# Attention stage: value, residual and projected rows moved in quarter and half tiles

## The diff under test

V of a batch (128 x 2048 float32, 1 MB) is loaded in four quarters of 256 KB in place of one transfer, and each quarter has its own semaphore. The quarters 0 and 1 are issued one and two slots after the even half has been multiplied with V, the quarters 2 and 3 one and two slots after the odd half. The residual rows `xb` (512 KB) are loaded in two halves, at lags -1 and 1 (the whole was at lag 1), and `x_mid` is stored in two halves (lags O_LAG + 4 and O_LAG + 6; the whole was at O_LAG + 6). The raw `lora_down` rows are taken four slots later, after odd halves. TensorE waits for two quarters ahead of each half, GpSimd for each half of `xb`.

```diff
--- before.py
+++ after.py
@@ -718,9 +718,9 @@
             norm = LayerNorm("c", st)
             s_first = [sem(f"s_first{i}") for i in range(GB)]
             s_neg = [sem(f"s_neg{i}") for i in range(KQ)]
-            s_v = [sem(f"s_v{i}") for i in range(2)]
-            s_xb = [sem(f"s_xb{i}") for i in range(2)]
-            s_x2st = [sem(f"s_x2st{i}") for i in range(2)]
+            s_v = [[sem(f"s_v{i}_{j}") for j in range(4)] for i in range(2)]
+            s_xb = [[sem(f"s_xb{i}_{j}") for j in range(2)] for i in range(2)]
+            s_x2st = [[sem(f"s_x2st{i}_{j}") for j in range(2)] for i in range(2)]
             s_dn = [sem(f"s_dn{i}") for i in range(2)]
             s_zero = [sem(f"s_zero{i}") for i in range(2)]
             (s_one, s_part, s_max, s_nhi, s_nlo, s_two, s_exp, s_pv, s_ev, s_o, s_sum, s_turn, s_inv, s_n, s_ohi, s_olo,
@@ -751,7 +751,7 @@
             def dn_at(s):
 
                 h = half_at(s, 2)
-                return h // 2 - 1 if h is not None and h % 2 == 0 and 0 <= h // 2 - 1 < KC else None
+                return h // 2 - 1 if h is not None and h % 2 and 0 <= h // 2 - 1 < KC else None
 
             @block.sync
             def _(sp):
@@ -763,10 +763,11 @@
                     if o:
                         load_kq(sp, o, k_in[o % KQ], q_in[o % KQ], s_kq[o % KQ])
 
-                def load_v(b):
+                def load_v(b, quarter):
                     if b >= 2:
-                        sp.wait_ge(s_pv, 2 * (b - 1))
-                    sp.dma_start(v_place[b % 2][:], v_pad[b * P:(b + 1) * P, :]).then_inc(s_v[b % 2], 16)
+                        sp.wait_ge(s_pv, 2 * (b - 2) + 1 + quarter // 2)
+                    cols = slice(quarter * HALF, (quarter + 1) * HALF)
+                    sp.dma_start(v_place[b % 2][:, cols], v_pad[b * P:(b + 1) * P, cols]).then_inc(s_v[b % 2][quarter], 16)
 
                 def place_max(o):
                     row = q_in[o % KQ]
@@ -775,14 +776,16 @@
                         sp.dma_start(row[STACK + i:STACK + i + 1].rearrange("r a p (b t) -> r (a p b) t", t=32).bitcast(F32),
                                      tile[o % NS][:].bitcast(F32)).then_inc(s_neg[o % KQ], 16)
 
-                def load_xb(b):
+                def load_xb(b, out):
+                    cols = slice(out * HALF, (out + 1) * HALF)
                     if b >= 2:
-                        sp.wait_ge(s_x2st[b % 2], 16 * (b // 2))
-                    sp.dma_start(xb[b % 2][:], x_t[b * P:(b + 1) * P, :]).then_inc(s_xb[b % 2], 16)
-
-                def store_x2(b):
-                    sp.wait_ge(s_x2, 2 * b + 2)
-                    sp.dma_start(x_mid[b * P:(b + 1) * P, :], xb[b % 2][:]).then_inc(s_x2st[b % 2], 16)
+                        sp.wait_ge(s_x2st[b % 2][out], 16 * (b // 2))
+                    sp.dma_start(xb[b % 2][:, cols], x_t[b * P:(b + 1) * P, cols]).then_inc(s_xb[b % 2][out], 16)
+
+                def store_x2(b, out):
+                    cols = slice(out * HALF, (out + 1) * HALF)
+                    sp.wait_ge(s_x2, 2 * b + out + 1)
+                    sp.dma_start(x_mid[b * P:(b + 1) * P, cols], xb[b % 2][:, cols]).then_inc(s_x2st[b % 2][out], 16)
 
                 def load_dn(n):
                     if n >= 2:
@@ -794,8 +797,8 @@
                         sp.wait_ge(s_pv, HALVES - 2)
                     if i == 2:
                         sp.wait_ge(s_dlo, KC)
-                        for j in range(2):
-                            sp.wait_ge(s_x2st[j], 2 * 16)
+                        for j in range(4):
+                            sp.wait_ge(s_x2st[j % 2][j // 2], 2 * 16)
                     sp.dma_start(first_y[i], x_mid[i * P:(i + 1) * P, :]).then_inc(s_first[i], 16)
 
                 for o in range(1, LAG):
@@ -807,18 +810,20 @@
                         load_oct(s + LAG)
                     if s == 0:
                         sp.dma_start(bo_row[:], bo.partition_broadcast(P)).then_inc(s_bo, 16)
-                        load_v(0)
-                    if s == 2:
-                        load_v(1)
-                    h = half_at(s, 1)
-                    if h is not None:
-                        if h % 2 and h // 2 + 2 < NB:
-                            load_v(h // 2 + 2)
-                        if h % 2:
-                            load_xb(h // 2)
-                    h = half_at(s, O_LAG + 6)
-                    if h is not None and h % 2:
-                        store_x2(h // 2)
+                    if 1 <= s < 9:
+                        load_v((s - 1) // 4, (s - 1) % 4)
+                    for quarter in range(4):
+                        h = half_at(s, 1 + quarter if quarter < 2 else quarter - 1)
+                        if h is not None and h % 2 == quarter // 2 and h // 2 + 2 < NB:
+                            load_v(h // 2 + 2, quarter)
+                    for out, lag in ((0, -1), (1, 1)):
+                        h = half_at(s, lag)
+                        if h is not None and h % 2:
+                            load_xb(h // 2, out)
+                    for out, lag in ((0, O_LAG + 4), (1, O_LAG + 6)):
+                        h = half_at(s, lag)
+                        if h is not None and h % 2:
+                            store_x2(h // 2, out)
                     if s == FIRST_V + 4 * (HALVES - 3) + 1:
                         for i in (2, 0, 1):
                             load_first(i)
@@ -831,8 +836,8 @@
                     n = dn_at(s + 6)
                     if n is not None:
                         load_dn(n)
-                for i in range(2):
-                    sp.wait_ge(s_x2st[i], 16 * (NB // 2))
+                for i in range(4):
+                    sp.wait_ge(s_x2st[i % 2][i // 2], 16 * (NB // 2))
 
             @block.tensor
             def _(pe):
@@ -867,8 +872,8 @@
                     if h is not None:
                         b = h // 2
                         pe.wait_ge(s_exp, 8 * h + 8)
-                        if h % 2 == 0:
-                            pe.wait_ge(s_v[b % 2], 16 * (b // 2 + 1))
+                        for quarter in (2 * (h % 2), 2 * (h % 2) + 1):
+                            pe.wait_ge(s_v[b % 2][quarter], 16 * (b // 2 + 1))
                         if h:
                             pe.wait_ge(s_ev, 4 * h)
                         for i in range(4):
@@ -999,7 +1004,7 @@
                     cols = slice(out * HALF, (out + 1) * HALF)
                     if out == 0:
                         pool.wait_ge(s_bog, 1)
-                        pool.wait_ge(s_xb[b % 2], 16 * (b // 2 + 1))
+                    pool.wait_ge(s_xb[b % 2][out], 16 * (b // 2 + 1))
                     pool.tensor_tensor(xb[b % 2][:, cols], xb[b % 2][:, cols], bo_row[:, cols], ALU.add).then_inc(s_xbo, 1)
 
                 for s in range(SLOTS):
```

## The program it belongs to

```python
def attention(q, k, v, Wq, bq, Wk, bk, Wv, bv, interference, amp, Wo, bo):
    def proj(x, W, bias):                       # 16 heads, dk = 16, 4 parts
        y = (x @ W.T + bias).reshape(b, s, H, dk, M)
        y = transpose(y, (0, 2, 1, 3, 4))
        return y + 0.1 * amp[0] * einsum('bhsdi,hij->bhsdj', y, interference)
    qh, kh, vh = proj(q, Wq, bq), proj(k, Wk, bk), proj(v, Wv, bv)
    scores = einsum('bhqdm,bhkdm->bhqkm', qh, kh) / sqrt(dk)
    out = einsum('bhqkm,bhkdm->bhqdm', softmax(scores, axis=3), vh)
    return transpose(out, (0, 2, 1, 3, 4)).reshape(b, s, dm) @ Wo.T + bo

def ffn(x, W_org, lora_down, lora_up, lora_keys, Wq):
    coeffs = softmax(x.mean(axis=1) @ Wq.T @ lora_keys.T / sqrt(128), axis=-1)
    h = einsum('bsi,eir->bser', x, lora_down)
    return x @ W_org.T + einsum('be,bser,ero->bso', coeffs, h, lora_up)

x = x + tanh(g_xattn[0]) * attention(layernorm(x), ctx, ctx, ...)
x = x + tanh(g_ffn[0]) * ffn(layernorm(x), ...)
```

## Where the time went without the edit

| what | before |
|---|---|
| median of 3 runs | 1533.59 us |
| the profiled execution, its own time | 1528.27 us |
| its span | 1525.4 us |
| TensorE busy, share of the span | 1399.2 us, 92% |
| attention stage, the stretch from 630 to 1100 us: TensorE busy | 403.08 of 470.00 us |
| in it, granted TensorE clock | 0.88 of full |
| in it, VectorE, ScalarE, GpSimd busy | 301.80, 246.36, 291.06 us |
| in it, mean busy share of the DMA engines, data moved | 0.60, 185 GB/s |

### Its profile

How to read it: one execution, slowest core, us unless ns; L and a number is a source line. 1 busy time by engine, 2 the same in 40 slices (tenths; PEclk the granted TensorE clock), 3 DMA queues, 4 the chain that set the end, 5 groups by cost and what they waited for, 6 DMA issues and landing times. The chain is left out here.

```text
span 1525.4 us, 22402 instructions
## 1 busy us (share of the span) xinstructions
PE 1399.2 (92%) x8464; PEld 1176.4 (77%) x8464; DVE 690.2 (45%) x1569; ACT 433.1 (28%) x800; POOL 308.4 (20%) x464
## 2 busy tenths in 40 slices
PE   7999999999999999478889989978868999999998
PEld 7887878878878888367777777767756888888887
DVE  5322131223654543566666667666576425333210
ACT  3311111011212222255555645545524001110100
POOL 0000000000000000146666666656720000000000
PEclk9999999999999999579989989998978999999999
DMA  6753635546467769755665765665461211211101
GB/s 199 209 160 131 145 138 137 153 131 166 159 167 180 173 162 259 200 162 180 208 186 180 216 189 179 193 192 169 142 244 46 84 69 55 84 42 70 55 28 55
DMA packets 178650, 224.89 MB, mean 147 GB/s; under 512 B 27120, under 2 KB 125424, under 8 KB 176496
## 3 DMA queue, kind: packets, MB, share of 16 engines
q1 hardware_dynamic: 178544, 223.47, 49.0%
HBM read 136.89 MB, written 85.46 MB: 146 GB/s over the span
## 5 line engine op out<-in xcount | busy, mean ns | idle before, releaser
L957 DVE TRANSPOSE_TENSOR_REDUCE part<-bank 128x16 f32<-128x512 f32 x256 | 166.1, 687 | 114.1 <-PE bank L862 113.4
L915 ACT ACTIVATE probT<-bank 128x512 f32<-128x512 f32 x256 | 139.7, 602 | 210.0 <-PE bank L893 209.9
L151 PE MATMUL bank<-place_a,w_hi 128*128 128x512 f32 x384 | 152.1, 396 | 7.9 <-DVE place_a L144 7.9
L495 DVE SCALAR_TENSOR_TENSOR stage_lo<-bank,bias_mixed,stage_hi 128x512 fp32r<-128x512 f32 x64 | 48.0, 751 | 240.1 <-ACT stage_hi L497 240.1
L152 PE MATMUL bank<-place_a,w_hi 128*128 128x512 f32 x384 | 150.2, 391 | 0.0
L153 PE MATMUL bank<-place_a,w_lo 128*128 128x512 f32 x384 | 150.1, 391 | 0.0
L990 POOL MEMSET q_in<- 98x1024 f32 x2 | 1.8, 951 | 616.7 <-POOLq L403 616.7
L497 ACT ACTIVATE stage_hi<-bank,bias_mixed 128x512 fp32r<-128x512 f32 x64 | 44.0, 688 | 268.1 <-PE bank L153 258.8
L847 PE MATMUL bank<-place_a,oT_hi 128*128 128x512 f32 x256 | 108.6, 424 | 2.3 <-ACT gated L906 1.5
L848 PE MATMUL bank<-place_c,oT_hi 128*128 128x512 f32 x256 | 107.2, 419 | 0.0
L849 PE MATMUL bank<-place_a,oT_lo 128*128 128x512 f32 x256 | 106.8, 417 | 0.0
(11 more groups left out here) (181 smaller groups left out, 2858.9 us busy)
## 6 DMA issues: line engine op xcount, KB each, us to landing
q_in<-q_rows SPq DMA_DIRECT2D x212, 100.0 KB
k_in<-k_rows SPq DMA_DIRECT2D x84, 196.0 KB
k_rows<-stage_hi SPq DMA_DIRECT2D x128, 128.0 KB, 2.5
v_pad<-v_out SPq DMA_DIRECT2D x32, 512.0 KB, 2.7
q_rows<-stage_hi SPq DMA_DIRECT2D x128, 128.0 KB, 2.5
v_place<-v_pad SPq DMA_DIRECT2D x16, 1024.0 KB, 7.7
v_place<-x_mid SPq DMA_DIRECT2D x30, 512.0 KB, 3.6
k_rows<-stage_lo SPq DMA_DIRECT2D x64, 128.0 KB, 2.5
```

The source lines that it names most:

```text
L151: nc.tensor.matmul(bank_ap, sh, mh, start=(i == 0), stop=False)
L495: lambda bank: nc.vector.scalar_tensor_tensor(out=lo[:], in0=bank[:], scalar=bias, in1=hi[:].bitcast(F32), op0=ALU.add, op1=ALU.subtract),
L915: act.activation(probT[o % NPT][:, i].rearrange("k a p q -> k (a p q)"), two_bank[i][:], ACT.Exp).then_inc(s_exp, 1)
L957: dve.tensor_reduce(part[at][:, :, 2 * i:2 * i + 2, :].rearrange("k a p b -> k a (p b)"), one_bank[i][:].rearrange("k (a b t) -> k a b t", ...
```

## On the chip

The kernel now needs 2.7% less time.

The changed kernel took 1489.08 us (median of 4 runs, 1485.93 to 1491.03) against 1530.73 us of the kernel before (4 runs, 1524.34 to 1536.25): ratio 0.9727, 95% interval 0.9681 to 0.9774, about 42 us less. The profiled execution took 1485.93 us and spans 1483.8 us, 41.6 us less than that of before.

What follows compares the result with a forecast made beforehand. The prediction took TensorE to bound the attention stage wherever DMA doesn't starve it. Holes 42 us plus clock 20 less give-back 3 made 59 us off, so 1475 us, between 1450 and 1508 us.

Steps and rivals of the forecast that it cites:

- The main mechanism: Attention stage: TensorE waits for the maximum's small transfer, late behind V and residual rows issued in one slot; 56.1 us.
- The bystander: GpSimd in the attention stage: its 43.6 us of waiting for the residual rows holds back the maxima it makes next.
- The holes: TensorE's waits for the maximum's small transfer, 56 us in 18 slots: 42 us of them were to go.
- a landing near 4 us: Small transfer of the maximum after the change: expected landing time, inside the slack of more than a slot.
- The clock: TensorE returns from holes at 1.2 GHz for 5.8 us; at most 40 us lost, half of it, 20 us, won back.
- The give-back: Stage packed closer: the same DMA work in less time adds waits for Q and K rows, 3 us in the sum.
- The way to slower: SyncE, issuing in order, blocked by extra waits ahead of small transfers: 16 us, 1550 us; slower by over 1%: chance 0.04.

## Review

### Why the prediction was right, and which of its sizes were off

Forecast were 1475 us (1450 to 1508) and faster; measured were 1489 us, 42 us less in place of 59. The main mechanism held, one step beside it was wrong, and one term of the sum was far too small.

**The cause.** The gain comes from no longer issuing 1 MB of V and 0.5 MB of residual rows in one slot ahead of the 4 KB transfer that carries the row maximum to the second product of K and Q. TensorE's waits for that transfer are called the holes here. With V alone spread over four slots the kernel took 1495.9 us, 34 of the 42 us, and the holes fell from 56.1 to 17.1 us. With the residual and projected rows alone spread it took 1521.5 us and the holes were 47.7 us; with both, 8.6 us. With the same quarters, halves and semaphores issued back to back in the old slots it took 1538.2 us against 1531.7, and the holes were 65.4 us. So the separate slots bring the gain, and the smaller pieces and their semaphores don't. Not separated is why the burst makes the small transfer late, by its place in SyncE's one queue or by the load on the DMA engines: no run issued the small transfer from another engine or in front of the large ones.

**The bystander.** The prediction named GpSimd's 43.6 us of waiting for the residual rows as something that holds back the next maxima. As a cause of the holes that step was wrong. With GpSimd's additions put two and three slots later that wait was zero, the holes stayed at 58.5 us, and the kernel took 1534.0 us, no gain. GpSimd then waited 61.0 us for the small transfer itself, which has to land before its tile is free: one wait was taken away and another was uncovered. In the changed kernel GpSimd waits 1.7 us for the small transfer and not at all for the residual rows. No term of the sum rested on this step.

**The holes.** 42 of the 56 us were forecast to go; 47.5 went. The forecast that a landing near 4 us is inside the slack held in the main: the small transfer into `q_in` lands in 3.8 us in the median, though the slowest small one still takes 7.8, and of the 56 us of holes 8.6 are left, the longest 2.9 us.

**The clock.** 20 us were forecast, measured were 11.5 us less of TensorE's busy time. The mechanism was right: the granted clock between 690 and 1050 us rose from 0.91 to 0.98, which is some 51 us less at 1.2 GHz (65 less 14) and worth up to half of that, 25 us. But rows of busy time also hold short stalls: between 690 and 1050 us, groups of four score products that take 0.73 to 0.75 us in place of 0.64 number 15 before and 65 after. At 0.1 us each that is an estimated 5 us of the difference; the rest was not taken apart.

**The give-back.** This term, what the stage gives back when it is packed closer, was mis-sized most: 3 us were forecast, as waits for Q and K rows. Those grew by 4.4 us, but a new wait came beside them. The projection of a batch waits for ScalarE's gate, its scaled copy of the batch before out of the bank, and that wait rose from 1.5 to 13.3 us: 4.4 + 11.8 = 16.2 us in all. The terms then are 47.5 + 11.5 - 16.2 = 43 us, against 41.6 between the two profiles. The step that failed was to see only DMA as what the closer stage would run into. With the 14 MB of V beyond the second batch left out, the waits for transfers fell by 11 us and the time stayed at 1487.6 us, as TensorE waited 30.8 us for ScalarE and VectorE in place of 20.8. So less DMA traffic buys no more time here; that the chain over ScalarE, VectorE and GpSimd is the next bound is argued from these waits and was not tested. Nor is the new wait itself the price: with the gates a slot earlier it vanished, and the kernel took 1506.1 us. Waits for maxima and exponentials grew by 8.8 and 11.3 us there, and TensorE's busy time by 12.9.

**The way to slower.** The prediction's way to a slower kernel, SyncE blocked by its added waits ahead of the small transfers, did not come about. Nowhere in the stage did SyncE's queue wait for the product with V, and between 640 and 1040 us never for GpSimd's stored halves; all its 23.7 us of such waits lie at the end of the stage, where the kernel before has 26.9. Its reserve did shrink: before the change it idled 112.2 us waiting for TensorE to free K and Q tiles, after it 28.5 us.

### What to carry to other kernels

Where an engine waits for a small transfer, look at what was issued in front of it in the same queue, and spread the large transfer over the slots in which its data isn't needed yet. The mean rate may rise all the same, here from 190 to 207 GB/s in the middle of the stage. Cutting the transfers without moving their issue brought nothing here (1538.2 us against 1531.7). And before a wait in a second engine is called a cause, ask whether the first one's hole follows it: GpSimd's 43.6 us of waiting for the residual rows could be taken away, another wait took its place, and neither the holes nor the time changed.

### What was not expected of the hardware

With most of the V loads left out of the changed kernel, the small transfer lands sooner and still buys no time: 3.8 us at 207 GB/s with them and 3.0 us at 170 GB/s without, 1489.1 and 1487.6 us.

In the kernel before, the hole at 702.7 to 706.9 us came from the one small transfer directly behind the burst (over 9 us from issue to use), while the median over the stage was lower before the change (3.1 us) than after it (3.8 us): a median to landing says nothing of the transfer that makes the hole.
